# Attention + quantised FFN block on one core: opening, mixing product, final pass and task order rewritten

### Which function is being tuned?

```python
def xattn(queries, keys, values, wq, wk, wv, wo):          # 16 heads of 8
    Q, K, V = (queries @ wq), (keys @ wk), (values @ wv)   # as (batch, head, 8, 64)
    corr = irfft(rfft(Q) * conj(rfft(K)))                  # over the 64 positions
    top_vals, top_idx = top_k(corr, 4)
    w = softmax(top_vals)
    out = sum(w[i] * roll(V along the 8 columns of a head, top_idx[i] % 8) for i in range(4))
    return out @ wo

def ffn(x, w1, conv_w, conv_b, w2):                        # 128 -> 512 -> 128
    h = bit_linear(x, w1)
    h = depthwise_conv1d(h, conv_w, conv_b)                # 3 taps along the sequence
    return bit_linear(silu(h), w2)

x = x + xattn(layernorm(x), ctx, ctx, wq, wk, wv, wo)
x = x + ffn(layernorm(x), w1, conv_w, conv_b, w2)
```

### What does the change do?

Every engine's task list is reordered, and the loops run longer (`LAST_LAG` 24), with other lags; TensorE's are counted from 17, VectorE's from 5. The loads of the identity, `wq`, `wk` and the tables are issued by ScalarE's queue at the start, and TensorE runs seven matmuls on a tile of ones before its first task. The weight quantisation is cut into tasks on GpSimd, the copies of the transposed weights go to ScalarE. Mixing is four products with V as a 128-column stationary tile (two sides of 64 channels, each in its own columns, with zeros elsewhere), instead of eight with 64 columns each; the mixing matrix is half as wide, and `wq`, `wk`, `wv` are read or stored in side order. `finish` on VectorE becomes a scaled copy on ScalarE (`unscale`) and an addition on GpSimd; `out_unit` goes to GpSimd; `above_s` is left out, as `2 / below - 1` is the same number. From chunk 13 on, hidden tiles alternate between bank45 and bank01, and the FFN's output goes to bank3.

```diff
+WARM_UP = 7
+TAIL = 12
-QUADS = 128 // 32
+QUADS = 64 // 32
-LAST_LAG = 8
+LAST_LAG = 24
...
-        vT = sb("vT", [128, 2, TOK])
+        v_side = sb("v_side", [128, 2, NB, 2, L])
-        mixT = sb("mixT", [128, 2, NB, 128])
+        mixT = sb("mixT", [128, 2, NB, 64])
...
+        def by_side(w):
+            return w.rearrange("k (h s d) -> k s h d", s=2, d=DH)
+        def hid_bank(c):
+            return bank01 if c.number > TAIL and (c.number - TAIL) % 2 else bank45
+        def hid_tile(c, j):
+            return hid_bank(c)[:, j // 2, j % 2 * TOK:(j % 2 + 1) * TOK]
+        def out_bank(c):
+            return bank3 if c.number > TAIL else bank67[:, 1]
... sync engine
-                for task, lag in ((load_x, 0), (load_res, 4), (turn_hq, 7), (load_ctx, 0), (store, 8)):
+                for task, lag in ((load_wvo, 2), (load_x, 0), (load_res, 3), (load_ctx, 0), (store, 11), (turn_hq, 8),
+                                  (load_ffn, 0)):
... GpSimd
+            pool.memset(v_side[:, :, :, :, :], 0.0).then_inc(s_const, 1)
+            def finish(c):
+                pool.wait_ge(s_ffn, c.number + 1)
+                if c.has(2):
+                    pool.wait_ge(out_stored[c.slot], 16 * c.turn)
+                pool.tensor_tensor(res[:, c.slot], ffn_s[:, c.slot], x2[:, c.number % X2_RING], ALU.add).then_inc(s_out, 1)
+            def unit_out(c):
+                pool.tensor_scalar(out_unit[:, c.slot], unit2_s[:, c.slot], w_base[:, 1:2], None, ALU.mult).then_inc(s_out_unit, 1)
+            def quant_w1(c):
+                if not c.has(1):
+                    pool.wait_ge(s_wscale, 1)
+                    pool.tensor_scalar(w1_q[:, :, :], w1_in[:, :, :], w_scale[:, 0:1], ROUND, ALU.mult, ALU.add).then_inc(s_w1r, 1)
+                    pool.wait_ge(s_w1r, 1)
+                    pool.tensor_scalar(w1_in[:, :, :], w1_q[:, :, :], -ROUND, -1.0, ALU.add, ALU.max).then_inc(s_w1c, 1)
+                    pool.wait_ge(s_w1c, 1)
+                    pool.tensor_scalar(w1_q[:, :, :], w1_in[:, :, :], 1.0, None, ALU.min).then_inc(s_w1q, 1)
...
-                for task, lag in ((hit_pairs, 3), (round_x, 5), (roll_sum, 3), (quant_x, 5), (near_heads, 3),
-                                  (quant_h, 7), (spread, 3), (variances, 0), (roots, 0), (norm2, 4), (prob, 2),
-                                  (hit, 2)):
+                for task, lag in ((quant_w2, 3), (quant_w1, 2), (norm2, 5), (finish, 10), (prob, 3), (hit, 3),
+                                  (quant_h, 7), (round_x, 5), (hit_pairs, 3), (quant_x, 5), (roll_sum, 3),
+                                  (near_heads, 3), (scale_taps, 4), (unit_out, 7), (order_wv, 1), (variances, 0),
+                                  (roots, 0), (spread, 3)):
... VectorE
-            def finish(c):
-                dve.wait_ge(s_out_ps, c.number + 1)
...
-                for task, lag in ((drop, 3), (moments1, 1), (lags, 3), (below, 3), (peak2, 7), (inv_below, 3),
-                                  (shift, 3), (grow, 3), (unit2, 7), (same, 3), (total, 3), (scale2, 7),
-                                  (inv_total, 3), (conv_left_4, 6), (peak1, 5), (conv_left_5, 6), (unit1, 5),
-                                  (scale1, 5), (conv_right_5, 6), (conv_right_4, 6), (spectrum, 2), (stats1, 0),
-                                  (finish, 8), (residual, 4), (turn_near, 3), (stats2, 4), (largest, 2), (moments2, 4)):
+                for task, lag in ((stats1, 5), (peak2, 12), (shift, 8), (grow, 8), (same, 8), (unit2, 12), (total, 8),
+                                  (scale2, 12), (inv_total, 8), (conv_left_4, 11), (spectrum, 7), (peak1, 10),
+                                  (conv_right_4, 11), (unit1, 10), (scale1, 10), (conv_left_5, 11),
+                                  (conv_right_5, 11), (moments1, 5), (residual, 9), (stats2, 9), (weight_bases, 7),
+                                  (largest, 7), (moments2, 9), (drop, 7), (lags, 7), (weight_sums, 5), (below, 7),
+                                  (center_wq, 0), (turn_near, 8), (inv_below, 7)):
... ScalarE
+            sc.dma_start(tab[:, T_ID:T_ID + 128], table[:, T_ID:T_ID + 128]).then_inc(s_ident, 16)
+            sc.dma_start(wq_s[:, :], wq).then_inc(s_wq_in, 16)
+            sc.dma_start(wk_s[:, :], wk).then_inc(s_wk_in, 16)
+            sc.dma_start(tab[:, 0:T_ID], table[:, 0:T_ID]).then_inc(s_table, 16)
+            sc.dma_start(tab[:, T_ID + 128:T_COLS], table[:, T_ID + 128:T_COLS]).then_inc(s_table, 16)
             act.wait_ge(s_const, CONSTS)
+            sc.copy(warm[:, :], round_s[:, :])
             def v(c):
                 act.wait_ge(s_v_ps, c.number + 1)
-                sc.copy(vT[:, c.slot], bank2[:, 0:TOK]).then_inc(s_v, 1)
+                for side in range(2):
+                    rows = slice(side * L, (side + 1) * L)
+                    last = sc.copy(v_side[rows, c.slot, :, side], bank2[rows, 0:TOK].rearrange("p (b l) -> p b l", b=NB))
+                last.then_inc(s_v, 1)
+            def unscale(c):
+                act.wait_ge(s_out_ps, c.number + 1)
+                if c.has(2):
+                    act.wait_ge(s_out, c.number - 1)
+                for t in range(NT):
+                    last = sc.activation(ffn_s[:, c.slot, t], out_bank(c)[:, t * D:(t + 1) * D], ACT.Copy, scale=out_unit[:, c.slot, t:t + 1])
+                last.then_inc(s_ffn, 1)
...
-                for task, lag in ((silu_product, 5), (v, 1), (silu, 5), (xc, 0), (xq_T, 4), (tanh_drop, 1), (q_k, 0),
-                                  (middle_tap_4, 4), (middle_tap_5, 4), (round_h, 5), (q_spectrum, 0), (mixed, 2)):
+                for task, lag in ((q_k, 1), (copy_w1T, 2), (middle_tap_4, 5), (q_spectrum, 1), (round_h, 6),
+                                  (copy_taps_T, 4), (copy_w2T, 3), (middle_tap_5, 5), (mixed, 3), (v, 1),
+                                  (unscale, 7), (xc, 0), (silu_product, 5), (silu, 5), (tanh_drop, 1), (xq_T, 4)):
... TensorE
+            def warm_up():
+                pe.wait_ge(s_ones, 1)
+                for _ in range(WARM_UP):
+                    mm(bank67[:, 1, 0:128], ones[:, :], ones[:, :], start=True, stop=True)
...
                 for b in range(NB):
-                    at = slice(b * L, (b + 1) * L)
-                    by_side = mixT[:, c.slot, b].rearrange("p (h s d) -> p s d h", s=2, d=DH)
-                    for side in range(2):
-                        last = mm(bank3[side * L:(side + 1) * L, at], vT[:, c.slot, at], by_side[:, side], start=True, stop=True)
+                    last = mm(bank3[:, b * L:(b + 1) * L], v_side[:, c.slot, b].rearrange("p n l -> p (n l)"),
+                              mixT[:, c.slot, b].rearrange("p (h d) -> p d h", d=DH), start=True, stop=True)
...
             def xq_T(c):
                 pe.wait_ge(s_xq, c.number + 1)
-                if c.has(1):
-                    pe.wait_ge(s_silu, c.number)
+                if c.number == TAIL + 1:
+                    pe.wait_ge(s_spec, CHUNKS)
+                elif c.has(1):
+                    freed = c.number - 1 if c.has(TAIL + 2) else c.number
+                    pe.wait_ge(s_silu, freed)
             def h_T(c):
                 pe.wait_ge(s_silu, c.number + 1)
-                if c.has(OUT_BEHIND + 1):
-                    pe.wait_ge(s_out, c.number - OUT_BEHIND)
             def output(c):
                 pe.wait_ge(hq_turned[c.slot], 16 * c.turn + 16)
-                pe.wait_ge(s_hr, min(c.number + OUT_BEHIND + 1, CHUNKS))
+                if c.number > TAIL:
+                    pe.wait_ge(s_x2, CHUNKS)
+                else:
+                    pe.wait_ge(s_hr, c.number + OUT_BEHIND + 1)
                 if c.has(1):
-                    pe.wait_ge(s_out, c.number)
+                    pe.wait_ge(s_ffn, c.number)
...
-                for task, lag in ((xc_T, 0), (corr, 1), (xq_T, 4), (h_T, 5), (q_and_k, 0), (hidden_4, 4),
-                                  (hidden_5, 4), (hidden_conv, 4), (dft, 0), (mixed, 2), (values, 0), (output, 6),
-                                  (project, 2)):
+                for task, lag in ((q_and_k, 18), (mean_wq, 0), (xq_T, 22), (turn_taps, 21), (h_T, 23), (turn_w1, 19),
+                                  (hidden_4, 22), (turn_w2, 20), (dft, 18), (hidden_5, 22), (hidden_conv, 22),
+                                  (mixed, 20), (values, 18), (mean_w, 18), (output, 24), (xc_T, 17), (project, 20),
+                                  (corr, 18)):
```

More of the change, by code:

```diff
@@ new lines, in quant_w2, with scale_taps @@
+            def quant_w2(c):
+                if not c.has(1):
+                    pool.tensor_scalar(w2_q[:, :], w2_in[:, :], w_scale[:, 1:2], ROUND, ALU.mult, ALU.add).then_inc(s_w2r, 1)
+                    pool.wait_ge(s_w2r, 1)
+                    pool.tensor_scalar(w2_in[:, :], w2_q[:, :], -ROUND, -1.0, ALU.add, ALU.max).then_inc(s_w2c, 1)
+                    pool.wait_ge(s_w2c, 1)
```

(85 more changed lines are left out.)

117 lines of the change are left out of this document (46 added, 71 removed).

### What does the profiler show before the change?

One profiled execution on the slowest core, in us unless ns is written; L12 is line 12 of the kernel. 1 busy time (PEld: TensorE's weight loads), 2 busy tenths in 40 slices (PEclk: granted clock), 3 DMA queues, 4 the chain that ended last, 5 costly groups with the idle time before them and its releaser, 6 DMA issues.

```text
span 196.9 us, 4141 instructions
## 1 busy us (share of the span) xinstructions
PE 165.3 (84%) x1294; PEld 139.5 (71%) x1294; DVE 162.8 (83%) x770; ACT 117.6 (60%) x258; POOL 121.8 (62%) x272
## 2 busy tenths in 40 slices
PE   0578777998999999999999999999999777848312
PEld 0457656877797979797979888888889666736201
DVE  1468677897999999999999999999999968855621
ACT  0323344477868686868685959586867637463420
POOL 3010657895796878787777878787868693750220
PEclk9999999999999999999999999999999969997975
DMA  6701022201022326241508160708040422403222
GB/s 166 203 1 53 14 70 80 73 10 58 0 64 73 91 69 101 64 113 50 134 27 112 51 158 8 163 0 137 0 107 14 97 53 53 60 23 80 68 49 70
DMA packets 36773, 13.88 MB, mean 70 GB/s; under 512 B 19088, under 2 KB 36624, under 8 KB 36752
## 3 DMA queue, kind: packets, MB, share of 16 engines
q1 hardware_dynamic: 36752, 13.62, 29.9%
HBM read 7.32 MB, written 2.10 MB: 48 GB/s over the span
## 4 chain that ended last, share of the span: by engine, by line
PE 74%; ACT 7%; DVE 7%; issue 4%; DMA 3%; SPq 2%; POOLq 1%; POOL 1%; DVEq 0%
PE bank L801 11%; PE bank L814 10%; PE bank L760 9%; PE bank L781 7%; PE bank L823 7%; PE bank L768 7%; PE bank L744 7%; PE bank L752 5%; PE bank L732 3%; PE bank L788 3%; PE bank L834 3%; PE bank L796 2%; DMA wo_s<-in_L_xattn_wo 2%; DMA hqT<-hq 1%; ACT hr L685 1%
## 5 line engine op out<-in xcount | busy, mean ns | idle before, releaser
L659 ACT ACTIVATE y<-bank,conv_bias,taps 128x256 f32<-128x256 f32 x48 | 25.4, 563 | 18.9 <-PE bank L814 11.2
L801 PE MATMUL bank<-xqT,w1T 128*128 128x256 f32 x96 | 25.1, 401 | 0.0
L685 ACT ACTIVATE hr<-bank,round_s,scale_s 128x512 f32<-128x512 f32 x32 | 23.0, 773 | 2.9 <-DVE scale_s L597 2.9
L398 POOL TENSOR_SCALAR hq<-hr 128x1024 bf16<-128x1024 f32 x16 | 16.8, 1048 | 11.7 <-ACT hr L685 11.7
L590 DVE TENSOR_REDUCE am<-bank 128x2 f32<-128x1024 f32 x16 | 19.5, 1219 | 5.3 <-PE bank L823 5.3
L814 PE MATMUL bank<-xqT,w1T_tap 128*128 128x256 f32 x96 | 23.3, 378 | 0.0
L565 DVE SCALAR_TENSOR_TENSOR y<-bank,taps,y 128x252 f32<-128x252 f32 x48 | 21.1, 465 | 2.6 <-ACT y L659 2.3
L760 PE MATMUL bank<-qk,tab 64*128 64x256 f32 x128 | 19.1, 419 | 4.0 <-ACT qk L638 4.0
L834 PE MATMUL bank<-w2T,hqT 128*128 128x128 bf16 x128 | 10.2, 224 | 12.6 <-issue 9.4
L814 PEld LDWEIGHTS bank<-xqT,w1T_tap 128*128 128x128 f32 x96 | 18.2, 190 | 2.6
L801 PEld LDWEIGHTS bank<-xqT,w1T 128*128 128x128 f32 x96 | 18.3, 205 | 2.1
(11 more groups left out here) (94 smaller groups left out, 417.9 us busy)
## 6 DMA issues: line engine op xcount, KB each, us to landing
x_in<-in_x SPq DMA_DIRECT2D x16, 128.0 KB, 2.5
ctx_in<-in_ctx SPq DMA_DIRECT2D x16, 128.0 KB, 2.7
x_res<-in_x SPq DMA_DIRECT2D x16, 128.0 KB, 2.6
result<-res SPq DMA_DIRECT2D x16, 128.0 KB, 2.1
w_in<-in_L_ffn_w SPq DMA_DIRECT2D x2, 256.0 KB, 3.7
hqT<-hq SPq DMA_TRANSPOSE x16, 2.7
tab<-in_table SPq DMA_DIRECT2D x1, 232.0 KB, 2.7
wq_s<-in_L_xattn_wq SPq DMA_DIRECT2D x1, 64.0 KB, 3.0
```

What stands on the lines that cost most here:

```text
L659: last = sc.activation(y[:, c.slot, j], hid_tile(j), ACT.Identity, bias=conv_bias[:, j:j + 1], scale=taps[:, j, 1:2])
L685: last = sc.activation(hr[:, c.slot, t], bank67[:, t], ACT.Identity, bias=round_s[:, 0:1], scale=scale2_s[:, c.slot, t:t + 1])
L801: last = mm(hid_tile(j), w1T[:, j], xqT[:, c.slot, :, 1:L + 1], start=True, stop=True)
```

### What were the times without the change?

| quantity | value |
|---|---|
| median of 3 runs | 197.89 us |
| profiled execution: its own time, its span | 198.68 us, 196.9 us |
| TensorE busy (matmul), whole span | 165.3 us, 84% |
| VectorE busy | 162.8 us, 83% |
| ScalarE busy | 117.6 us, 60% |
| GpSimd busy | 121.8 us, 62% |
| one scaled copy out of PSUM on ScalarE, 128x128 (L638) | 0.37 us |
| one copy of 128x256 out of PSUM on ScalarE (`vT`, L643) | 0.41 us |
| one pass of `finish` on VectorE, two per chunk (L605) | 0.34 us |
| `above_s` (L502), `out_unit` (L598) on VectorE, one each per chunk | 0.16 us, 0.20 us |
| spread of the mixing matrix on GpSimd, 128x512 (L376) | 1.04 us |
| one rounding pass of 128x512 on ScalarE (L685), two per chunk | 0.77 us |
| FFN hidden peak on VectorE (L590) | 1.22 us |

### What was expected?

The prediction took TensorE to bound the middle, with VectorE hardly looser. From 197.9 us it took 1 (middle), 4 (opening) and 5 (drain) to reach 187.9 us, range 182 to 194.5.

### Faster or slower?

Slower: a run takes 2.7% more time than it did.

The changed kernel takes 203.17 us (median of 4 executions, 202.45 to 204.67), the kernel before 197.81 us (197.58 to 199.96) on the same chip. The ratio is 1.0273, 95% interval 1.0228 to 1.0318. The forecast was 187.9 us.

A forecast was written before the change was run, and what follows sets the result against it.

The forecast's parts named there:

- TensorE is the bound in the middle: Middle: TensorE bounds the 9.52 us chunk, busy for all 90 us; VectorE, at 89.06 us, is hardly looser.
- Mixing takes 0.84 us instead of 1.02, 2 us in all; half of it may be lost; 1 us saved.: Middle: mixing saves 0.18 us per chunk over some 11 chunks, 2 us; half taken as lost, 1 us saved.
- in-order ScalarE on a loop with TensorE: Middle, rival: chunks take 10.1 us instead of 9.5, kernel ends at 205 us; slower by over 2% at 0.06.
- The opening brings 4 us.: Opening: earlier loads, warmed matmuls, quantisation off VectorE's path; first DFT 3 us sooner, second a little more; 4 us saved.
- Alternating banks take 1.5 to 2 us from each of three steps of the drain; 5 us saved.: Drain: hidden tiles wait for the silu freeing bank45; alternating banks save 6 us, less 1 us for finish: 5 us.
- The 1 us that it gave back for a finish in two passes: Drain: 1 us taken off the 6 us saved, for a finish now in two passes on two engines.
- VectorE's relief: Middle: VectorE loses two finish passes, above_s and out_unit, 1.0 us per chunk; gives slack but no time of its own.

### Why was the prediction wrong?

**The main cause.** The last pass of the FFN, which was two scaled additions on VectorE (0.61 us per chunk), became a scaled copy on ScalarE (0.62 us) and an addition on GpSimd (0.74 us). Put back alone on VectorE (with four result buffers in place of two), it took the kernel from 2.7% slower than before to level: ratio 1.0020 (0.9975 to 1.0064) against 1.0273 (1.0228 to 1.0318). The profiled span fell from 200.6 to 198.1 us (196.9 before): 1.4 us less in the middle (from the tap products of chunk 0 to those of chunk 11), 1.4 us less in the drain behind it, 0.2 us more in the opening. The buffers are not the gain, as GpSimd's addition never waited for a store. The change cost time in two places.

**Forecast and measured.** 187.9 us was the sum of 1 us saved in the middle, 4 in the opening and 5 in the drain. In the profiled executions the middle got 1.6 us longer, the opening 0.1 to 1.3 us shorter and the drain 2.3 to 3.4 us longer, by where in a step one cuts. All three terms missed, the drain by most.

*The middle.* ScalarE works its list in order, and the silu of a chunk stands behind the new copy. One step of the changed kernel on ScalarE, and then TensorE's weight load of the transposes that wait for this silu (timeline: start us, us, engine, line, operation):

```profile
101.83 0.62 ACT L726 ACTIVATE ffn_s<-bank,out_unit 128x128 f32<-128x128 f32 x2
102.34 0.58 ACT L668 COPY xcT<-bank 128x512 f32<-128x512 f32 x1
102.81 0.50 ACT L712 ACTIVATE h<-bank,conv_bias 128x256 f32<-128x256 f32 x1
103.18 0.86 ACT L715 ACTIVATE h<-y 128x768 f32<-128x768 f32 x1
```

```profile
104.15 0.20 PEld L879 LDWEIGHTS bank<-tab,xq 128*128 128x128 f32 x2 [0.20 <-issue]
```

Silu ends at 104.04 and the load starts at 104.15, after 0.20 us of idle time that the profile names only as issue. Without the copy ahead of it (last pass on VectorE) the gap is gone and the chunk takes 9.5 us instead of 9.67. That run took the addition off GpSimd too; that it is the copy which holds the middle is read from these times. ScalarE is 85% busy there and no bound by its share; it is late at one point.

*The end.* From the last output matmul to the last result, kernel before:

```profile
192.87 1.03 PE L834 MATMUL bank<-w2T,hqT 128*128 128x128 bf16 x8 [3.24 <-DMA hqT<-hq]
...
193.94 0.61 DVE L605 SCALAR_TENSOR_TENSOR res<-bank,out_unit,x 128x128 f32<-128x128 f32 x2 [3.66 <-PE bank L834]
```

and changed kernel:

```profile
195.82 1.04 PE L918 MATMUL bank<-w2T,hqT 128*128 128x128 bf16 x8 [5.95 <-DMA hqT<-hq]
196.89 0.62 ACT L726 ACTIVATE ffn_s<-bank,out_unit 128x128 f32<-128x128 f32 x2 [4.86 <-PE bank L918]
197.59 0.72 POOL L420 TENSOR_TENSOR res<-ffn_s,x 128x256 f32<-128x256 f32 x1 [3.32 <-ACT ffn_s L726]
```

1.68 us became 2.49; with the last pass put back it is 1.68 again.

**Point by point.**

*"TensorE is the bound in the middle"* held: it is busy for 90.00 and 89.66 of 90 us, at full clock, in the two kernels.

*"Mixing takes 0.84 us instead of 1.02, 2 us in all; half of it may be lost; 1 us saved."* Missed: the middle got 1.6 us longer. The price of the new product was taken from the correlation, whose neighbours on TensorE are others; behind the tap products it takes 0.94. The projection of V takes 0.20 us less and the output projection 0.05, which the sum did not have. What failed is that only the change's own products were priced. The new order of the list has costs of its own on the bound engine: +0.20 us for hidden tiles split by the DFT (with the DFT behind them they took 1.30 us again) and +0.06 for the projections of q and k, which now have other neighbours and read in side order (which of the two is not shown). The wait for silu came to 0.23 us. Together it is 0.16 us per chunk the wrong way. The prediction had that wait as its rival, in-order ScalarE on a loop with TensorE. It was the right mechanism and was given too little weight (half of 2 us lost), and as a rival too large a size: 10.1 us per chunk, where 9.67 was measured.

*"The opening brings 4 us."* The first DFT starts 4.2 us sooner (2.7 us in an execution without the spare banks, in which TensorE stayed slow), so the mechanism ahead of it was right. What failed is the step from there: quantisation was read as off the path once it left VectorE. GpSimd needs 4.15 us for a weight that VectorE does in 1.37, and TensorE waits 2.2 us for it ahead of the second chunk's DFT, then 1.4 us for GpSimd ahead of the first mixing. At the tap products of chunk 0 the gain was 0.1 us, at the mixing behind them 1.3. With the quantisation alone put back on VectorE those tap products come at 37.3 instead of 39.6 us and the kernel takes 1.0149 (1.0061 to 1.0237) of the time before instead of 1.0273. Executions in which TensorE came to full speed at like times agree: 36.7 and 36.9 us in two kernels that quantise on VectorE against 39.6, and 40.4 against 43.0 where it stayed slow until after 16 us.

*"Alternating banks take 1.5 to 2 us from each of three steps of the drain; 5 us saved."* The largest miss; the drain got 2.3 us longer, and its last hidden tiles start 8.8 and 8.9 us apart instead of 8.1 and 8.0. Two things failed. First, the hidden tiles were read as held by the shared bank alone. But the task between xq's transposes and the hidden tiles in TensorE's list is the transposition of h, and it waits for the very same silu. Changed kernel, TensorE and ScalarE:

```profile
160.74 0.44 PE L879 MATMUL bank<-tab,xq 128*128 128x128 f32 x2 [1.72 <-POOL xq L412]
161.08 1.84 PE L904 MATMUL bank<-tab,h 128*128 128x128 f32 x8
```

```profile
160.20 0.83 ACT L715 ACTIVATE h<-y 128x768 f32<-128x768 f32 x1
```

Silu ends at 161.03; a free bank lets two short transposes go ahead of it and nothing else, and those now wait for xq, not far ahead of silu. Taking the spare banks away lengthened the drain by 1.5 us in the changed kernel and by 2.5 us in the one with both parts back on VectorE (one profiled execution each): a gain of a quarter to under a half of the 6 us that the prediction took for them. The 1 us that it gave back for a finish in two passes was about right (0.8). Second, the lists that feed the drain's loop were not read. In GpSimd's list the bf16 pass of h had moved ahead of the quantisation of x, and VectorE's unit of x meets it. Changed kernel, VectorE and GpSimd:

```profile
155.17 0.69 DVE L591 TENSOR_SCALAR unit_s<-am 128x2 f32<-128x2 f32 x1
...
157.91 0.79 DVE L591 TENSOR_SCALAR unit_s<-am 128x2 f32<-128x2 f32 x1
```

```profile
155.08 0.75 POOL L420 TENSOR_TENSOR res<-ffn_s,x 128x256 f32<-128x256 f32 x1
...
157.63 1.04 POOL L424 TENSOR_SCALAR hq<-hr 128x1024 bf16<-128x1024 f32 x1 [0.67 <-ACT hr L732]
```

The unit of 128x2 starts under the addition (it ends at 155.83, the unit at 155.86) and under the bf16 pass (158.67 and 158.70), and takes 0.69 and 0.79 us; alone it takes 0.16. In the middle, from 78 us on, it happens to one of the two units of every step (0.69 us each): 12.4 us for 32 of them, against 6.2 us before the change. It is one place where VectorE's relief went; with the last pass put back on VectorE the 32 take 6.9 us. The Trainium skill, "SBUF — State Buffer", section "SBUF: two separate sides", describes one pair of SBUF ports that GpSimd shares with some of VectorE's operations (those in a two-port mode or with two inputs in SBUF), under an exclusive lock held for the whole instruction. The trace fits that: these two lengthened operations end 0.03 us behind GpSimd's. That the units run in such a mode no run here shows. With the bf16 pass put back behind the quantisation of x, the units take 6.3 us in all and the drain is 2.1 us shorter than the changed kernel's (one execution each; two executions of one drain differed by 1.0 us). In the kernel with the last pass and the quantisation on VectorE the same move gains nothing (drain 0.6 us longer) and costs 0.35 us per chunk in the middle, so its worth hangs on the rest of the lists.

*What stays open.* In the kernel with the last pass and the quantisation on VectorE and without the spare banks the drain still takes 54.7 us, against 51.75 before: some 3 us of the drain belong to the rest of the change, the new order of the lists among it, and which part costs them is not shown. How much of the 0.23 us at xq's transposes would go if the silu were moved ahead of the new copy in ScalarE's list was not tried. With both parts on VectorE one execution took 195.18 us and three 199.1 to 199.8; a gain over the kernel before by their sum is likely from the parts, and not shown.

### What carries over to other kernels?

Before giving work to an engine with idle time, look at what stands behind it in that engine's in-order list and who waits for it; 0.6 us more on ScalarE, which was 75% busy, went with 0.17 us more in every 9.5 us step, because the task behind it was the one the bound engine waits for. Before pricing a freed buffer, read the very next task in the list: if it waits for the same event, the buffer is worth only what lies between the two. Look for the same short VectorE operation with two durations: the longer one may be lying under a GpSimd pass. Try the move before counting on it, as the same one took 2.1 us off the drain in one list and cost 0.35 us per chunk in another. When two orders of a list are compared part by part, check what stands on which side of the cut: one DFT made 1.3 us of gain look like 0.1.

### What did the runs show of the hardware?

Three passes over 128x512 (multiply and add; add and maximum; minimum) took 0.70, 1.95 and 1.50 us on GpSimd and 0.50, 0.44 and 0.43 us on VectorE. The kinds of arithmetic cost alike on VectorE and differ by almost three times on GpSimd.

The seven matmuls on ones do not make the opening fast every time. They run from 0.98 to 4.3 us at the lower of the two speeds: their 14 records take 3.36 us, where 8 of the same shape take 0.87 us in the middle. In the two kernels with the same opening code (both parts on VectorE, with and without the spare banks) the first DFT was:

```profile
9.51 2.08 PE L848 MATMUL bank<-qk,tab 64*128 64x256 f32 x8 [1.08 <-ACT qk L681]
```

```profile
8.59 1.13 PE L848 MATMUL bank<-qk,tab 64*128 64x256 f32 x8 [1.08 <-ACT qk L681]
```

In the first, TensorE stayed at half speed until after 16 us, in the second from 6.4 us on it ran at full speed; the tap products of chunk 0 came at 40.4 and 36.7 us. The granted clock reads 1.00 from 5 to 15 us in both, so the column does not show this difference and the matmuls' own durations do. The Trainium skill, "TensorE: Matmul & The Clock Gate", section "What's actually happening", has TensorE at 1.2 GHz after idling and at 2.4 GHz once it has been busy; the two durations, 2.08 and 1.13 us, are near that ratio. It makes executions of one opening differ by 3.7 us here, and by 3.4 us between the changed kernel (39.6 us) and the one that only leaves out its spare banks (43.0 us, with the first DFT at 2.08 us again). That is more than what most single edits here are worth.
